# A two-layer graph convolution with expert feed-forward: first-layer mixes by half pairs in PSUM, offset words read ahead, second-layer tables loaded earlier

**Profile.** The page is one execution under the profiler, slowest core; times in us unless marked ns, Lnnn a source line. Parts: engine busy times, 40 slices in busy tenths (PEclk is TensorE's granted clock), DMA queues, the critical chain, the costliest instruction groups (busy, mean ns, idle before and its releaser), DMA issues.

```text
span 4573.3 us, 121524 instructions
## 1 busy us (share of the span) xinstructions
PE 3739.2 (82%) x38021; PEld 3274.4 (72%) x38022; DVE 3167.9 (69%) x8384; ACT 884.6 (19%) x2488; POOL 3260.8 (71%) x3388
## 2 busy tenths in 40 slices
PE   2576677777777777766649999999999999999999
PEld 2455555555555555555439999999999999999998
DVE  6577677777777676776646767676676767677674
ACT  5000000000000000000003333333333333333333
POOL 1777777777777777777577777777777777777770
PEclk7565565665665666656559999999999999999999
DMA  7666655555555555555456666565656566555561
GB/s 230 177 187 195 176 165 168 166 166 168 164 168 168 164 168 167 165 168 164 122 168 173 173 173 170 169 171 168 170 167 171 168 172 174 169 170 168 171 171 21
DMA packets 359003, 762.96 MB, mean 167 GB/s; under 512 B 130103, under 2 KB 182108, under 8 KB 358657
## 3 DMA queue, kind: packets, MB, share of 16 engines
q0 software_dynamic: 215360, 663.86, 50.8%
q1 hardware_dynamic: 129381, 81.62, 6.8%
q10 hardware_dynamic: 14112, 16.06, 1.0%
HBM read 725.50 MB, written 35.78 MB: 166 GB/s over the span
## 4 chain that ended last, share of the span: by engine, by line
PE 58%; DVE 21%; issue 11%; POOL 6%; DMA 3%; ACT 1%; DVEq 0%; POOLq 0%; SPq 0%; ACTq 0%
PE bank L1468 16%; PE bank L1481 15%; PE bank L1381 13%; DVE mixed L1015 7%; DVE inv L1048 6%; POOL slot L603 6%; PE bank L1413 4%; PE bank L1377 4%; PE bank L1443 2%; PE bank L1444 2%; DMA slot<-table,idx 2%; DVE scaled L1055 2%; DVE hot L1030 2%; DVE inv L1047 1%; DVE mixed L1013 1%
## 5 line engine op out<-in xcount | busy, mean ns | idle before, releaser
L603 POOL DMA_INDIRECT slot<-table,idx x3354 | 3239.2, 966 | 1129.2 <-issue 913.9
L1381 PE MATMUL bank<-hot,slot 128*128 (+1 forms) x21168 | 1252.1, 213 | 62.6 <-DMA slot<-table,idx 53.3
L1381 PEld LDWEIGHTS bank<-hot,slot 128*128 128x128 bf16 x21168 | 1002.8, 108 | 124.6 <-issue 68.3
L1377 PE MATMUL bank<-hot,ones_b 128*128 x1764 | 401.1, 227 | 645.6 <-DVE scaled L1055 224.4
L1377 PEld LDWEIGHTS bank<-hot,ones_b 128*128 128x128 bf16 x1764 | 181.3, 103 | 931.0 <-issue 871.4
L1468 PE MATMUL bank<-root_sb,ffn_w 128*128 128x128 f32 x6272 | 773.3, 278 | 0.0
L1481 PE MATMUL bank<-ffn_w,act 128*128 128x256 f32 x3136 | 757.7, 384 | 1.0 <-DVE root_sb L1142 0.7
L1468 PEld LDWEIGHTS bank<-root_sb,ffn_w 128*128 128x128 f32 x6272 | 741.7, 192 | 8.1
L1481 PEld LDWEIGHTS bank<-ffn_w,act 128*128 128x128 f32 x3136 | 569.3, 190 | 65.1 <-issue 1.1
L1015 DVE SCALAR_TENSOR_TENSOR mixed<-scaled,small,mixed 128x256 f32<-128x256 f32 x1372 | 573.7, 481 | 12.2
L1015 DVE SCALAR_TENSOR_TENSOR mixed<-scaled,comp_sb,mixed 128x256 f32<-128x256 f32 x1372 | 573.4, 480 | 10.5
(11 more groups left out here) (158 smaller groups left out, 2415.0 us busy)
## 6 DMA issues: line engine op xcount, KB each, us to landing
slot<-table,idx POOLq DMA_INDIRECT x3354, 3.1
inv<-inv_d SPq DMA_DIRECT2D x98, 256.0 KB
table<-ffn_w SPq DMA_DIRECT2D x7, 1344.0 KB, 6.0
table<-parts ACTq DMA_DIRECT2D x49, 192.0 KB, 2.9
ffn_w<-in_L_ffn_W_dram SPq DMA_DIRECT2D x16, 512.0 KB, 5.4
typed_x_d<-zn ACTq DMA_DIRECT2D x49, 128.0 KB
zn<-in_x_dram SPq DMA_DIRECT2D x48, 128.0 KB
root_sb<-typed_x_d SPq DMA_DIRECT2D x48, 128.0 KB
```

What stands on the lines that cost most here:

```text
L603: gp.indirect_dma_start(out=slot[:, k, :], out_offset=None, in_=table[layer], in_offset=bass.IndirectOffsetOnAxis(ap=idx[:, h, k:k + 1], a ...
L1377: t.matmul(C[:, at], ones_b[:, :], oh, start=(k == 0), stop=(k == TILES - 1), skip_group_check=True)
L1381: last = t.matmul(S[f][:, at], slot[:, k, q * D + f * P:q * D + (f + 1) * P], oh, start=(k == 0 and q == 0), stop=(k == TILES - 1 and q == ...
```

**Timings so far.**

| quantity | value |
|---|---|
| median of 3 runs | 4573.32 us (4568.72 to 4576.09) |
| the profiled execution, its own time | 4575.97 us |
| its span in the profile | 4573.3 us |
| TensorE busy | 3739.2 us, 82% |
| VectorE busy | 3167.9 us, 69% |
| GpSimd busy | 3260.8 us, 71% |
| gathers (L603) | 3354, 966 ns each |
| layer 0, by its gathers | 120 to 2248 us |

**Computes.**

```python
def _rgcn_conv(x, edge_index, edge_type, basis, comp, root, bias):
    n = x.shape[0]
    W = jnp.einsum('rb,bde->rde', comp, basis)
    h = jnp.einsum('nd,rde->nre', x, W)
    src, dst = (edge_index[0], edge_index[1])
    msg = h[src, edge_type]
    seg = dst * R + edge_type
    sums = jax.ops.segment_sum(msg, seg, num_segments=n * R)
    cnt = jax.ops.segment_sum(jnp.ones((msg.shape[0],), msg.dtype), seg, num_segments=n * R)
    mean = sums / jnp.maximum(cnt, 1.0)[:, None]
    agg = mean.reshape(n, R, -1).sum(axis=1)
    return agg + x @ root + bias
...
h = jax.nn.relu(_rgcn_conv(x, edge_index, edge_type, basis0, comp0, root0, bias0))
h = jax.nn.relu(_rgcn_conv(h, edge_index, edge_type, basis1, comp1, root1, bias1))
ht = jnp.einsum('nd,tde->nte', h, lin_w)
out = jnp.take_along_axis(ht, node_type[:, None, None], axis=1)[:, 0, :]
return out + lin_b[node_type]
```

**Change tried.** Layer 0's mix, its word reads, and layer 1's first loads.

- The mix of layer 0 runs once per block instead of once per pair: `mix_half` has 32 operations on half the nodes. The sums of relations 0 to 6 grow in PSUM (banks 6 and 7), and the last relation writes `mixed`. It stands before the second block's `scale` for h = 0, and behind it for h = 1.
- In the last pair of layer 0 `save` of the pair before runs behind the mix instead of ahead of it. The bias product moves from bank 6 to the free half of bank 5, and `save` waits for it at its front.
- TensorE reads a layer 0 block's four offset words at the block's front, before it waits for `scale`, instead of one word ahead of every fourth tile.
- The tables (indices, targets, offsets) of the first two blocks of layer 1 are loaded as soon as the blocks that used their buffers are summed, instead of behind the last store of layer 0.

```diff
         HP = bank[4:6]
         YP = bank[6:8]
         ROOTED = bank[5]
+        BIAS = bank[5][:, D:2 * D]
+
+        def accumulated(b):
+
+            at = b % 2 * D
+            return bank[6 + b // 2][:, at:at + D].rearrange("p (k n) -> p k n", k=HALVES)
         LG = T2[:, 384:384 + EXPERTS]
...
             load_bias_nodes(PAIRS - 1, LAST)
+            for h in range(2):
+                summed(sp, PAIRS, h, back=2)
+                load_tables(h, h)
             sp.wait_ge(tr_done, PAIRS)
             sp.dma_start(basis_sb[:, :, :, :].rearrange("p b k e -> p (b k) e"),
                          basis1.rearrange("b (k p) e -> p (b k) e", p=P)).then_inc(basis_in[1], 16)
             sp.wait_ge(inv_out, 16 * PAIRS)
             sp.wait_ge(root_ps, PAIRS)
-            sp.wait_ge(bias_out, 16 * (PAIRS + START))
             def load_inv(h, G, p):
                 sp.wait_ge(sc_ready, G * 2 + (START + h - 1))
...
             with sp.If(general):
                 sp.wait_ge(parts_out, 16 * PAIRS)
                 general_sums(1)
+                for h in range(2):
+                    load_edges(h, PAIRS, 0)
             for h in range(2):
-                load_edges(h, PAIRS, 0)
                 load_inv(h, PAIRS, 0)
+            sp.wait_ge(bias_out, 16 * (PAIRS + START))
             def store_out(r, n=P):
                 sp.wait_ge(y_acc, 2 * START + (r + 1) * EXPERTS)
...
                     v.tensor_copy(g_sum, T2[:, 0:MCOLS]).then_inc(edge_sum_out, 1)
                     assert chg.n == 3
-            def mix_bases(layer, G, first=0, last_=MIXES, at=0):
+            def mix_bases(G, first=0, last_=MIXES, at=0):
                 if first == 0:
-                    if not isinstance(G, int) or G > 0:
-                        dve.wait_ge(tr_done, G)
+                    dve.wait_ge(tr_done, G)
                     dve.wait_ge(sc_ready, G * 2 + (START + 2))
                 for j in range(first, last_):
                     r, b = divmod(j, NBASIS)
-                    s = comp_sb[layer][:, r * NBASIS + b:r * NBASIS + b + 1]
+                    s = comp_sb[1][:, r * NBASIS + b:r * NBASIS + b + 1]
                     if r == 0:
                         ins = v.tensor_scalar(mixed[:, b, :, :], scaled[:, at, :, r, :], s, None, ALU.mult)
                     else:
...
                     if b == NBASIS - 1 and r < R - 1:
                         ch.link(ins)
                 if last_ == MIXES:
+                    ins.then_inc(mixed_ready, 1)
+
+            def mix_half(p, h):
+
+                nodes = slice(h * BD, (h + 1) * BD)
+                dve.wait_ge(sc_ready, p * 2 + (START + 1 + h))
+                for j in range(MIXES):
+                    r, b = divmod(j, NBASIS)
+                    s = comp_sb[0][:, r * NBASIS + b:r * NBASIS + b + 1]
+                    acc = accumulated(b)[:, :, nodes]
+                    to = acc if r < R - 1 else mixed[:, b, :, nodes]
+                    if h == 0 and j == MIXES - NBASIS and (not isinstance(p, int) or p > 0):
+                        dve.wait_ge(tr_done, p)
+                    if r == 0:
+                        ins = v.tensor_scalar(to, scaled[:, 0, :, r, nodes], s, None, ALU.mult)
+                    else:
+                        ins = v.scalar_tensor_tensor(out=to, in0=scaled[:, 0, :, r, nodes],
+                                                     scalar=s, in1=acc, op0=ALU.mult, op1=ALU.add)
+                    if b == NBASIS - 1 and r < R - 1:
+                        ch.link(ins)
+                if h == 1:
                     ins.then_inc(mixed_ready, 1)
             def one_hots(h, G, bank_free=None):
...
             def save(p):
                 dve.wait_ge(root_ps, p + 1)
+                dve.wait_ge(bias_ps, p + 1)
                 v.tensor_copy(featT[:, :, bass.ds(p * P, P)],
                               ROOTED[:, 0:D].rearrange("p (k n) -> p k n", k=HALVES)).then_inc(feat_saved, 1)
                 dve.wait_ge(hi_done, p + 1)
...
                 v.tensor_tensor(rest[:, :], T2[:, 0:D], parts[:, 0, :], ALU.subtract).then_inc(rest_done, 1)
                 dve.wait_ge(mid_done, START + p + 1)
                 v.tensor_tensor(parts[:, 2, :], rest[:, :], parts[:, 1, :], ALU.subtract).then_inc(lo_done, 1)
-                dve.wait_ge(bias_ps, p + 1)
-                v.tensor_tensor(zn[:, :], YP[0][:, 0:D], zn[:, :], ALU.add).then_inc(bias_added, 1)
+                v.tensor_tensor(zn[:, :], BIAS, zn[:, :], ALU.add).then_inc(bias_added, 1)
             def bias_mask(p):
                 dve.wait_ge(bias_node_in, p * 32 + 32)
...
                     scale(0, h, 0, 0)
                     if h == 0:
                         one_hots(0, 1)
-                mix_bases(0, 0)
+                    mix_half(0, h)
                 one_hots(1, 1)
                 bias_mask(0)
                 base = ch.base + ch.n
...
                     scale(0, 0, p, p)
                     if more:
                         one_hots(0, p + 1)
+                    mix_half(p, 0)
                     scale(0, 1, p, p)
-                    save(p - 1)
-                    mix_bases(0, p)
+                    if more:
+                        save(p - 1)
+                    mix_half(p, 1)
                     if more:
                         one_hots(1, p + 1)
+                    else:
+                        save(p - 1)
                     bias_mask(p)
-                per = 4 + (R - 1)
+                per = 4 + 2 * (R - 1)
                 with dve.Fori(1, PAIRS - 1) as p:
                     ch.begin(p * per + (base - per))
                     body(p)
...
-                        mix_bases(1, y + PAIRS, 0, 4, at)
+                        mix_bases(y + PAIRS, 0, 4, at)
...
                     self.layer, self.k = layer, 0
                     self.one = bass.ds(b & 1, 1) if h is None else slice(h, h + 1)
                     self.at = slice(b, b + 1) if static else bass.ds(b, 1)
-                    pe.wait_ge(sc_ready, n + START)
-                    pe.wait_ge(hot_ready, n + 1)
+                    self.words = []
+                    if layer == 0:
+                        pe.wait_ge(hot_ready, n + 1)
+                        pe.sem_inc(pe_waited, 1)
+                        for w in range(WORDS):
+                            self.read_word(w)
+                        pe.wait_ge(sc_ready, n + START)
+                    else:
+                        pe.wait_ge(sc_ready, n + START)
+                        pe.wait_ge(hot_ready, n + 1)
                     self.full = 16 * n + 16 if static else pe.snap(n * 16 + 16, min_val=16)
+
+                def read_word(self, w):
+                    self.words.append(pe.alloc_register(f"word{next(loads)}"))
+                    pe.reg_load(self.words[w], off[0:1, self.one, w:w + 1])
                 def more(self, count):
                     for k in range(self.k, self.k + count):
...
                     elif k == 0:
                         at, full = slice(0, COLS), self.full
                     else:
-                        if field == 0:
-                            self.word = pe.alloc_register(f"word{next(loads)}")
-                            w = (k - 1) // FIELDS
-                            pe.reg_load(self.word, off[0:1, self.one, w:w + 1])
-                        col = bass.RuntimeValue.of_register_unchecked(self.word, min_val=0, max_val=1 << 27)
+                        w = (k - 1) // FIELDS
+                        if field == 0 and self.layer == 1:
+                            self.read_word(w)
+                        col = bass.RuntimeValue.of_register_unchecked(self.words[w], min_val=0, max_val=1 << 27)
                         col = (col >> (FIELD * field)) & (SLOTS - R)
                         at, full = bass.ds(col.with_bounds(min_val=0, max_val=TOP), COLS), self.full
                     oh = hot[:, self.one, k, :]
...
                     last = t.transpose(T2[:, k * P:(k + 1) * P], hcur[:, k, :], ident[:, :])
                 last.then_inc(hT_done, 1)
                 pe.wait_ge(feat_saved, START + p)
+                pe.wait_ge(bias_added, START + p)
                 for o_ in range(HALVES):
                     for k in range(HALVES):
                         last = t.matmul(ROOTED[:, o_ * P:(o_ + 1) * P], root_sb[:, 1, k, o_ * P:(o_ + 1) * P],
                                         hcur[:, k, :], start=(k == 0), stop=(k == HALVES - 1))
                 last.then_inc(root_ps, 1)
                 pe.wait_ge(bias_mask_done, p + 1)
-                pe.wait_ge(bias_added, START + p)
-                t.matmul(YP[0][:, 0:D], tmaskT[:, :], linb_sb[:, :], start=True, stop=True).then_inc(bias_ps, 1)
+                t.matmul(BIAS, tmaskT[:, :], linb_sb[:, :], start=True, stop=True).then_inc(bias_ps, 1)
             def typed(q, j, r):
                 if j == 0:
...
                 pe.wait_ge(basis_in[1], 16)
                 pe.wait_ge(ffn_in, 16 * (2 * EXPERTS + 1))
```

(8 more changed lines are left out.)

**After the run.** Faster: a run takes 0.63% less time than it did.

The changed kernel takes 4543.95 us (median of 4 runs, 4542.78 to 4546.63) against 4572.96 for the kernel before (median of 4 runs, one more than in the table above): a ratio of 0.9937, 95% interval 0.9923 to 0.9951, or 29 us. The span of the profiled execution falls from 4573.3 to 4541.6 us; before, that execution took 3 us more than the median, after, 0.6 us less. Of these 31.7 us, 23.8 are gained before the last gather of layer 0 starts (2247.64 us before, 2223.80 after) and 8.0 at the turn between the layers; layer 1 takes as long as before.

What follows compares the result with a forecast made beforehand. The prediction took GpSimd's issue of gathers to bound layer 0, unchanged. Gains at the turn of 1.8, 3 and 4 us, less about 0.6, were summed to 8 us, giving 4565 us, between 4550 and 4586.

Steps and rivals of the forecast that it cites:

- the turn between the layers: From layer 0's last means to layer 1's first gather: on the path, 8 us shorter in sum, moving layer 1 forward.
- GpSimd's issue of gathers sets layer 0: Layer 0: GpSimd issues gathers one every 1.27 us, with 0.3 us waits between them, and this sets its time.
- the change brings nothing there: Layer 0: earlier matmuls let no gather start earlier, so early words and half pairs should gain nothing.
- Moving the last `save` but one behind the last mix: At the turn: the 1.8 us that save takes between the last means and the mix goes away.
- The mix: Last mix of layer 0: 13.0 us for whole pairs, about 10 for half the nodes, taking off 3 us.
- Tables loaded early: Start of layer 1: with tables already there, the first gather starts close to the last store, 4 us earlier.
- the wait for the bias product: At the turn, in save: waiting earlier for this product gives back about 0.6 us of the gain.
- VectorE's load: Layer 0: 64 half operations instead of 32 whole ones add some 6 us to about 32 per pair; fits in 43.4.
- the feared way to a slower kernel: Layer 0: half operations cost 0.42 us, VectorE becomes the bound at about 46 us a pair, 4660 us in all.
- Half pairs and early words bring nothing: Layer 0: halving the mix and reading offset words ahead gain nothing, as earlier matmuls start no gather earlier.

**Why the prediction was wrong.**

It said 4565 us, between 4550 and 4586, from a gain of 8 us at the turn between the layers alone; measured were 4543.95 us, after 4572.96 before.

- **GpSimd's issue of gathers sets layer 0: right.** Before and after, it issues one behind the other with 0.3 us between them, and its idle time in layer 0 over 1677 gathers is 531.7 us before and 531.8 after.
- **So the change brings nothing there: wrong, and this is the step that failed.** It took the 1.27 us from gather to gather as fixed, and weighed the sums in PSUM only as a possible cost on VectorE. But 1.25 is what a gather needs when undisturbed (0.95 and 0.30), and the rest was lost beside VectorE's mix of the relations. Moving the sums to PSUM took the gather in layer 0 from 964 to 950 ns, 23.8 us over 1677 of them, and that is the main cause of the measured gain of 29 us. With its sums put back in SBUF the changed kernel took 1.0014 of the time of the kernel before; with results written to SBUF but the second input read from PSUM, 0.993, at 948 ns a gather; with the second input read from SBUF and results written to PSUM, 1.0018, at 972 ns. So what stretches a gather is the mix operation's second input in SBUF; its first is there in all of these.
- **The Trainium skill has this rule**: "SBUF — State Buffer", section "Who interferes with whom", says that a VectorE instruction with two SBUF inputs contends with a GpSimd instruction that reads SBUF, and that one with at most one SBUF input, outside the two-port modes, doesn't. The trace agrees: 48 ns more per gather, on average over 233, beside the mix with both inputs in SBUF, under 1 ns beside the mix with its sum in PSUM. That the gather reads its indices from SBUF fits; which of its accesses waits, no run here shows. The prediction did not use it.
- **The turn between the layers, 8 us: right in sum, and partly by luck.** GpSimd's one long wait, for the whole table of layer 1, went from 46.75 to 38.76 us. Moving the last `save` but one behind the last mix gave 1.8 (1.82 us from means to mix before, 0.02 after), as said. The mix took 3.7 us less (13.01 to 9.27) instead of 3. Tables loaded early, less the wait for the bias product, gave 2.3 (18.73 us from the mix's end to the first gather before, 16.42 after) instead of 3.4: the last `save` waited 0.9 us for the bias product instead of 0.6, as that product had to wait for a later load of the node types, and the first gather came 1.07 us after the store that it waited for had landed (4.27 before), where the prediction had it close to that store. One term too small and one too large nearly cancel.
- **VectorE's load, 6 us more to a pair, which still fits: right, though nearer 5.** It was busy 599 instead of 514 us in 700, or 36.7 of 42.9 us to a pair instead of 31.9 of 43.4. A half operation with its sum in PSUM takes 0.29 us, so the feared way to a slower kernel, 0.42 us for it, did not come about.
- **Half pairs and early words bring nothing: right for each, not for both.** Without early words the changed kernel kept its gain (0.9933); with whole pairs (0.9943) its wait at the turn was 4.0 us longer, 42.73 us, and no more was lost in layer 0. But with neither of them, the kernel before with sums in PSUM alone won only 0.14% (0.9986): the gathers were at 949 ns, but 12.7 us came back as idle time of GpSimd, because TensorE and VectorE, which wait on each other in turn, take 43.25 us a pair in that form, and the undisturbed gathers 42.9.

**What to carry to other kernels.**

When an engine issues without a gap, look at how the length of its instruction is spread, and at what the other engines do beside the long ones: a mean of 964 ns where most take 950 is time to be had. If GpSimd issues gathers all the time, keep long runs of VectorE work with two SBUF inputs away from it, for example with the running sum in PSUM. And when the first bound gets faster, check that the second, here the ring of TensorE and VectorE, lies lower: without half pairs and early words the two were within 1% of each other.

**What was not expected of the hardware.**

- GpSimd's gather instructions, 0.95 us each, are stretched to 1.01 and 1.21 us beside VectorE operations that share no data with them and are issued every 0.43 us. Others beside the same run of operations are not: 116 of 233 took less than 0.96 us.
- A scalar-tensor-tensor operation with a sum read from and written to PSUM costs no more than one in SBUF: at 128x128 344 to 355 ns in the four variants that put second input and output in PSUM or SBUF, at 128x256 485 ns in PSUM and 481 in SBUF.
- First products (L1013 of the kernel before), four in 1.31 us at 128x256 elements against 0.43 us for each of L1015, stretched the 23 gathers mostly beside them by only 3 ns; all 23 had begun 0.25 to 0.42 us before the products, so other phases stay open. The Trainium skill, "SBUF — State Buffer", section "Who interferes with whom", counts a one-input operation in a two-port mode among those that contend. Whether these ran in one, no run here shows.
